# A recommender kernel with two interaction layers: other batch order, more steps through PSUM, exchanged operands in the last MLP run

### Which function is being tuned?

```python
e = stack([tbl_f[ids[:, f]] for f in range(39)], axis=1)     # B x 39 x 16
def cin(h, h0, W, b):                                        # W: 128 x (H*39)
    z = einsum('bhd,bmd->bhmd', h, h0).reshape(B, -1, 16)
    return relu(einsum('oc,bcd->bod', W, z) + b)
y0 = cin(e, e, W0, b0)                                       # layer 0
y1 = cin(y0[:, :64], e, W1, b1)                              # layer 1
f = sum(concat([y0[:, 64:], y1], 1), -1)                     # B x 192
h = relu(concat([f, dense_ctx], 1) @ W_top1 + b_top1)        # 208 -> 512
h = relu(h @ W_top2 + b_top2)                                # 512 -> 256
y = h @ W_top3                                               # 256 -> 1
```

### What does the change do?

The first five batches' lists put layer 1 of the batch ahead of layer 0 of the next (before, only the first list did). Splitting (three entries) and base (the fourth) of batches 2 to 7 move to other places. Layer 0 of batch 2 and the last two layer-1 steps of batches 2 and 3 take their rotations through PSUM, by the code eight steps more, and the DMA runs that only these used are dropped. Two gathers fewer go out at once; four wait for layer-0 matmuls. In the last MLP run layer 1 is rectified piece by piece, layer 2 has the hidden rows as stationary operand, the bias comes from a matmul with ones, VectorE does the rectifying and the last dot product, and a matmul with an identity turns the scores into a row. Six matmuls whose result is not used stand between these pieces. The diff, cut (the loads of the added constants, the renamed arguments and the first MLP run's unchanged part are left out):

```diff
...
-PREPARE = {1: ((0, 0), (0, 1), (0, 2), (0, LAG + 1)), 2: ((0, 8), (0, 9), (0, 10), (0, 10)),
-           3: ((1, 4), (1, 5), (1, 6), (1, 5)), 4: ((2, 0), (2, 1), (2, 2), (1, 11))}
-PREPARE.update({k: ((k - 3, 10), (k - 3, 11), (k - 3, 12), (k - 3, 8)) for k in range(5, NT)})
-AT_ONCE, AT_LAYER0 = 2 * PER_GROUP, 2
+PREPARE = {1: ((0, 0), (0, 1), (0, 2), (0, LAG + 1)), 2: ((0, 11), (0, 12), (0, 13), (0, 13)),
+           3: ((1, 5), (1, 6), (1, 7), (1, 7)), 4: ((2, 4), (2, 5), (2, 6), (2, 7)),
+           5: ((3, 3), (3, 4), (3, 5), (3, 5)), 6: ((3, 10), (3, 11), (3, 12), (3, 13))}
+PREPARE.update({k: ((k - 3, 11), (k - 3, 12), (k - 3, 13), (k - 3, 10)) for k in range(7, NT)})
+AT_ONCE = 2 * PER_GROUP - 2
 SUM_AT = 9
+KEEP_UP = [2, 2, 2]
+LATE_STEP = 8
 MLP_ROWS = [(0, 5 * BT), (5 * BT, B)]
 MLP_T, MLP_AT, MLP_LEAD = 6, [4, 8, 12], 2
...
 def steps_of(t):
-    return LAST_ORDER if t == NT - 1 else ORDER if t else FIRST_ORDER
+    return LAST_ORDER if t == NT - 1 else ORDER if t > 4 else FIRST_ORDER
 def schedule():
...
     return order
-def in_psum(t, layer):
-    return t == 0 or (t == 1 and layer == 0)
+def in_psum(t, layer, i):
+    return t == 0 or (t in (1, 2) and layer == 0) or (t in (2, 3) and layer == 1 and i >= LATE_STEP)
+def by_dma(t, j):
+    return t > 0 and not all(in_psum(t, 1, s // 2) for s in range(*RUNS[j]))
 def prepared_in(t, p, what):
...
             return t // 2 + t % 2
         def rots_in(t, j):
-            return run_sems[j][t % 2], 16 * nth(t)
+            return run_sems[j][t % 2], 16 * sum(by_dma(k, j) for k in range(t % 2, t + 1, 2))
         def rows_by_d(t):
             return rows[:, t, :].rearrange("p (j d) -> p d j", d=D)
...
             def rotations(t):
                 for j, (lo, hi) in enumerate(RUNS):
+                    if not by_dma(t, j):
+                        continue
                     if t >= 3:
                         sp.wait_ge(z_made, number[(t - 2, 1, (hi - 1) // 2)] + 1)
...
             for t in range(NT):
                 for j in range(PER_GROUP):
                     at = t * PER_GROUP + j
-                    if at >= AT_ONCE:
-                        pool.wait_ge(z_made, S0 + max(0, at - AT_ONCE - AT_LAYER0 + 1))
+                    k = at - AT_ONCE
+                    if 0 <= k < S0:
+                        pool.wait_ge(w_done, k + 1)
+                    elif k >= S0:
+                        pool.wait_ge(z_made, k + 1)
                     pool.indirect_dma_start(rows[:, t, j * D:(j + 1) * D], None, tables,
                                             bass.IndirectOffsetOnAxis(ap=idx[:, at:at + 1], axis=0))\
                         .then_inc(gathered[t], 16)
...
+                    pe.wait_ge(zeroed, 1)
+                    nc.tensor.matmul(last_out(), ones[:, :], bias_row[:, :], start=True, stop=False)
...
+            def keep_up(n):
+                for _ in range(n):
+                    nc.tensor.matmul(accs[0], sels[:, 0, :], ep[:, 0, :], start=True, stop=True)
+            def last_run():
+                lo, hi = MLP_ROWS[1]
+                n = hi - lo
+                pe.wait_ge(y0_out, 3 * NT)
+                keep_up(KEEP_UP[0])
+                pe.wait_ge(feat1_last, 1)
+                for m in range(N1 // 128):
+                    nc.tensor.matmul(mlp_out_of(1, 0, m), top1a[:, m * 128:(m + 1) * 128],
+                                     feats[:, 0, lo:hi], start=False, stop=True).then_inc(h1_done, 1)
+                keep_up(KEEP_UP[1])
+                for k in range(N1 // 128):
+                    pe.wait_ge(h1_made, 2 + k)
+                    row = nc.tensor.matmul(last_out(), hid1[:, k, 0:n], top2[:, k, :], start=False,
+                                           stop=k == N1 // 128 - 1)
+                row.then_inc(row_made, 1)
+                keep_up(KEEP_UP[2])
+                pe.wait_ge(last_made, 1)
+                nc.tensor.matmul(ps[0:1, 5, 0:n], last_score[:, :], identity[:, :], start=True, stop=True)\
+                    .then_inc(s_done, 1)
...
                     if t == MLP_T and p in MLP_AT:
                         if p == MLP_AT[0]:
                             mlp_first(0)
-                        mlp_layer(0, MLP_AT.index(p))
+                        mlp_layer(MLP_AT.index(p))
             for m in range(n - LAG, n):
-                if m == n - 1:
-                    mlp_first(1)
                 products(m)
-            for layer in range(3):
-                mlp_layer(1, layer)
+            mlp_first(1)
+            last_run()
         @block.scalar
         def _(act):
...
+            def last_hidden():
+                n = MLP_ROWS[1][1] - MLP_ROWS[1][0]
+                for m in range(N1 // 128):
+                    act.wait_ge(h1_done, 2 + m)
+                    nc.scalar.activation(hid1[:, m, 0:n], mlp_out_of(1, 0, m),
+                                         ACT.Relu, bias=biast1[:, m:m + 1]).then_inc(h1_made, 1)
+                lo, hi = MLP_ROWS[1]
+                act.wait_ge(s_done, 2)
+                nc.scalar.activation(score[:, lo:hi], ps[0:1, 5, 0:n], ACT.Copy).then_inc(s_made, 1)
...
             layer0_out(1)
             prepare(2)
+            layer1_out(0)
             base_out(2)
             copy_features(2)
-            layer1_out(0)
             prepare(3)
+            layer0_out(2)
             base_out(3)
             copy_features(3)
-            layer0_out(2)
+            layer1_out(1)
             prepare(4)
             base_out(4)
             copy_features(4)
-            layer1_out(1)
-            for t in range(2, NT):
-                if t + 3 < NT:
+            layer0_out(3)
+            layer1_out(2)
+            prepare(5)
+            base_out(5)
+            copy_features(5)
+            for t in range(3, NT):
+                if 6 <= t + 3 < NT:
                     prepare(t + 3)
                 if t == MLP_T:
                     dense_in(0)
-                    mlp_out(0, 0)
+                    mlp_out(0)
                 if t + 1 < NT:
                     layer0_out(t + 1)
-                if t + 3 < NT:
+                if 6 <= t + 3 < NT:
                     base_out(t + 3)
                     copy_features(t + 3)
                 if t == MLP_T:
-                    mlp_out(0, 1)
-                    mlp_out(0, 2)
+                    mlp_out(1)
+                    mlp_out(2)
                 if t == NT - 1:
                     dense_in(1)
                 layer1_out(t)
-            for layer in range(3):
-                mlp_out(1, layer)
+            last_hidden()
         @block.vector
         def _(dve):
...
                     if t == NT - 1 and p == 3:
                         last_sum(0)
             last_sum(1)
+            dve.wait_ge(row_made, 1)
+            dve.wait_ge(mlp_in, 16 * MLPS)
+            nc.vector.scalar_tensor_tensor(weighted[:, :], last_out(), 0.0, top3_row[:, :], ALU.max, ALU.mult,
+                                           accum_out=last_score[:, :]).then_inc(last_made, 1)
 def kernel(**inputs):
...
```

More of the change, by code:

```diff
@@ L104, in psum_users @@
         for p, (layer, i) in enumerate(steps_of(t)):
-            if in_psum(t + 1 - layer, layer):
+            if in_psum(t + 1 - layer, layer, i):
                 users.append(("step", n))
@@ L111, in psum_users, with dlrm_cin_program @@
     return users
-def dlrm_cin_program(nc, dense_t, ids, first_row, tables, w0_a, w0_b, b0, w1_all, b1, wt1, bt1, wt2, bt2, wt3,
-                     sel_bent, sel_slots, copies, out):
+def dlrm_cin_program(nc, dense_t, ids, first_row, tables, w0_a, w0_b, b0, w1_all, b1, wt1, bt1, wt2, bt2, wt3, bt2_row,
+                     wt3_row, unit, sel_bent, sel_slots, copies, out):
     f32, bf16, i32 = mybir.dt.float32, mybir.dt.bfloat16, mybir.dt.int32
@@ L119, in dlrm_cin_program @@
     number = {step: n for n, step in enumerate(order)}
-    psum_rank = {n: k for k, n in enumerate(n for n, (t, layer, _) in enumerate(order) if in_psum(t, layer))}
+    psum_rank = {n: k for k, n in enumerate(n for n, step in enumerate(order) if in_psum(*step))}
     users = psum_users()
@@ L145, in dlrm_cin_program @@
         top3 = sb("top3", [128, N2 // 128], f32)
+        last = MLP_ROWS[-1][1] - MLP_ROWS[-1][0]
+        ones = sb("ones", [1, last], f32)
+        bias_row = sb("bias_row", [1, N2], f32)
+        top3_row = sb("top3_row", [last, N2], f32)
+        weighted = sb("weighted", [last, N2], f32)
+        last_score = sb("last_score", [last, 1], f32)
+        identity = sb("identity", [last, last], f32)
         ids_in = sb("ids_in", [128, NT * PER_GROUP], i32)
@@ L172, in mlp_bank, with last_out @@
             if run:
-                return ps[:, (m, 4, 5)[layer], :]
+                return ps[:, (m, 4)[layer], :]
             return slot((f"mlp {layer}", run))[:, m // 2 if layer == 0 else 0, :]
+        def last_out():
+            return ps[0:last, 4, 0:N2]
         def mlp_out_of(run, layer, m):
@@ L219, in dlrm_cin_program @@
```

(55 more changed lines are left out.)

### Where does the old version spend its time?

How to read it: one execution, slowest core, us unless ns; L and a number is a source line. 1 busy time by engine, 2 the same in 40 slices (tenths; PEclk the granted TensorE clock), 3 DMA queues, 4 the chain that set the end, 5 groups by cost and what they waited for, 6 DMA issues and landing times.

```text
span 288.7 us, 1672 instructions; the slowest of 8 cores (277.4 to 288.7 us)
## 1 busy us (share of the span) xinstructions
PE 226.7 (79%) x554; PEld 100.4 (35%) x554; DVE 157.5 (55%) x151; ACT 44.6 (15%) x81; POOL 93.6 (32%) x84
## 2 busy tenths in 40 slices
PE   0009559928984790399799999999999999989966
PEld 0004224413331340134343444444344366434435
DVE  3125065433271970647776986797597676765010
ACT  1011041041001120300410131131020113000021
POOL 3877333412262773435488783000000000000000
PEclk9999959996979597589999999999999999999985
DMA  6705103798697289755675795586488000000000
GB/s 146 275 9 118 28 2 58 181 279 297 166 269 265 59 184 249 269 169 161 197 252 154 223 300 192 184 273 225 114 274 304 0 0 0 2 0 0 0 0 0
DMA packets 24471, 42.40 MB, mean 147 GB/s; under 512 B 3545, under 2 KB 5354, under 8 KB 24335
## 3 DMA queue, kind: packets, MB, share of 16 engines
q1 hardware_dynamic: 18676, 37.14, 40.8%
q10 hardware_dynamic: 3227, 4.50, 5.2%
q0 software_dynamic: 2560, 0.66, 3.8%
HBM read 39.49 MB, written 2.80 MB: 146 GB/s over the span
## 4 chain that ended last, share of the span: by engine, by line
PE 52%; DMA 15%; DVE 10%; issue 8%; POOL 6%; another core or an unknown queue 3%; ACT 3%; ACTq 1%; DVEq 0%
PE ps L322 46%; DMA rows<-tables,idx 10%; POOL rows L282 6%; DVE z L552 6%; DMA rots<-copies 3%; PE ps L360 2%; DVE ep L570 1%; ACTq L487 1%; DMA copies<-rots 1%; DMA first<-first_row 1%; ACT parts L412 1%; PE ps L353 1%; PE ps L301 1%; DVE feats L576 1%
## 5 line engine op out<-in xcount | busy, mean ns | idle before, releaser
L322 PE MATMUL ps<-z,w1s 128*128 128x512 f32 (+1 forms) x320 | 149.3, 614 | 6.8 <-DVE z L552 6.1
L282 POOL DMA_INDIRECT rows<-tables,idx x80 | 93.4, 1167 | 82.1 <-DVE z L552 63.9
L552 DVE TENSOR_TENSOR z<-rots,y 128x1024 f32<-128x1024 f32 x70 | 84.6, 1220 | 28.5 <-PE ps L322 27.9
L322 PEld LDWEIGHTS ps<-z,w1s 128*128 128x128 f32 (+1 forms) x320 | 61.8, 196 | 84.2 <-issue 74.1
L322 PE MATMUL ps<-z,w0s 117*128 117x512 f32 x112 | 56.1, 643 | 1.9 <-DVE z L552 1.9
L301 PE MATMUL ps<-ep,selb 128*128 128x512 bf16 x8 | 3.8, 481 | 47.8 <-DVE ep L570 26.4
L552 DVE TENSOR_TENSOR z<-rots 117x1024 f32<-117x1024 f32 (+1 forms) x24 | 26.1, 1089 | 16.2 <-PE ps L322 9.5
L322 PEld LDWEIGHTS ps<-z,w0s 117*128 117x128 f32 x112 | 22.6, 206 | 31.3 <-issue 28.1
L552 DVE TENSOR_TENSOR z<-ps,y 128x1024 f32<-128x1024 f32 x10 | 12.2, 1220 | 18.2 <-ACT y L441 10.4
L558 DVE TENSOR_TENSOR rest<-rows,parts 128x160 f32<-128x160 f32 x8 | 3.4, 422 | 30.8 <-ACT parts L412 30.8
L301 PEld LDWEIGHTS ps<-ep,selb 128*128 128x128 bf16 x8 | 0.8, 100 | 52.8 <-DVE z L552 29.2
(11 more groups left out here) (27 smaller groups left out, 47.9 us busy)
## 6 DMA issues: line engine op xcount, KB each, us to landing
rots<-copies SPq DMA_DIRECT2D x42, 768.0 KB, 5.8
rots<-copies SPq DMA_DIRECT2D x7, 256.0 KB
copies<-rots ACTq DMA_DIRECT2D x7, 234.0 KB
w1s<-w_all SPq DMA_DIRECT2D x1, 1280.0 KB
rows<-tables,idx POOLq DMA_INDIRECT x80
copies<-rots ACTq DMA_DIRECT2D x7, 156.0 KB
sels<-sel_slots ACTq DMA_DIRECT2D x1, 640.0 KB
top<-wt ACTq DMA_DIRECT2D x1, 512.0 KB
```

The lines of the kernel that those rows point to most:

```text
L282: pool.indirect_dma_start(rows[:, t, j * D:(j + 1) * D], None, tables, bass.IndirectOffsetOnAxis(ap=idx[:, at:at + 1], axis=0))\
L322: last = nc.tensor.matmul(accs[layer], weights, z[0:r, n % NZ, c, :], start=first_step and c == 0, stop=final and c == len(chunks(layer, i ...
L552: nc.vector.tensor_tensor(z[0:r, n % NZ, 0:w, :], operand, factor.unsqueeze(1).to_broadcast([r, w, COLS]), ALU.mult).then_inc(z_made, 1)
```

### How long did it take before?

| what | value |
|---|---|
| time, median of three | 291.24 us (290.67 to 291.6) |
| profiled execution | 290.47 us, span 288.7 us on the slowest core |
| spans of the eight cores | 277.4 to 288.7 us |
| TensorE matmul busy | 226.7 us (79%) |
| VectorE, GpSimd, ScalarE busy | 157.5, 93.6, 44.6 us |
| chain that ended last, TensorE share | 52% |
| chain, DMA share (gathered rows) | 15% (10%) |

### Did it help?

The kernel now needs 14.3% less time.

The changed kernel takes 250.09 us (median of six, 249.25 at the lowest) against 291.25 us: a ratio of 0.857, interval 0.852 to 0.862, or 41 us. The ratio is taken from the two of these six executions in which both dies ended within 1% of each other; in the other four, cores 4 to 7 ended later at a lower clock (0.93 in one of 264.07 us). The forecast was 265 us, 256 to 276.

What follows compares the result with a forecast made beforehand. TensorE was taken to bound the dense half from 145 to 277 us and late gathered rows to stop it before. Sum: 291.2 - 20 - 5 + 3.4 - 4 = 265.6 us; predicted 265 us, range 256 to 276.

Steps and rivals of the forecast that it cites:

- The waits for gathered rows: Before 145 us, TensorE stops of 6.1, 5.9 and 11.9 us, 24 in all, for late rows; 20 us come back.
- wait for copies: Layer 0 of batch 2 no longer waits for its copies; no size given.
- The clock: Clock 0.85 over 15.5 us of TensorE time behind the longest stop cost 2.3 us; with other stops, 5 us gained.
- Replications against copies: Eight steps more through PSUM, two matmuls each, at 0.43 us a step: 3.4 us added.
- The last MLP run: At the end, 16 short matmuls become eight, rectifying overlaps layer 1, one VectorE instruction replaces a layer: 4 us saved.
- The risk that was named: Copies of batches 3, 4 and 5 come late behind full DMA engines, some 10 us each: about 296 us; slower 0.03.
- the dense half: From 145 to 277 us TensorE hardly stops; only removed work would help, and the change takes none out.

### Why the prediction named the main cause and was 15 us short

The main cause is the places of the splitting. VectorE splits a batch's gathered rows into three bf16 parts at a fixed place of its list of steps; at the new places it runs on while a later batch's rows are under way, and TensorE with it. With the places of batches 2 to 4 alone put back, the changed kernel took 277.3 us instead of 250.1; 27 of the 41 us hang on them.

- **The waits for gathered rows.** The forecast read three stops of TensorE of 6.1, 5.9 and 11.9 us, 24 us in all, and gave 20 back, leaving 4 for batch 3 because only one more product was put in front of its split. This term was mis-sized. In the two stages with late rows TensorE's idle time fell from 6.1 + 21.8 to 0.4 + 1.6 us, 25.9 us, though most of what is left are two new waits of 0.8 us. Batch 3's stop went whole. So did two stops of 1.9 us that had no term: one at the split of batch 5, and one in front of layer 0 of batch 2, whose wait for copies the forecast named without a price. One step was enough for batch 3 because its rows came sooner: 2.65 us after its last gather began, against 5.56 us before and 7.31 us with the old places put back. At the new places that gather goes out ahead of the DMAs that read batch 2's copies (66.65 against 68.91 us). With the old layer order put back these rows took 8.99 us, and TensorE stopped for 4.1 us at that split, which is what the forecast had left. VectorE was late at that split as well, since it waits for replications in front of it (10.5 us in twelve pieces between 40 and 130 us): ScalarE, with the rows in hand, waited 3.0 us for VectorE.
- **The clock.** The forecast put 5 us on it, 2.3 of them behind the longest stop. In the same two stages the mean granted clock, a mix of the two levels 1.2 and 2.4 GHz, rose from 0.84 and 0.85 to 1.00 and 0.98. By the forecast's own reckoning, busy time times the missing share of clock, these stages lost 15.1 x 0.16 + 55.9 x 0.15 = 10.8 us before and 51.3 x 0.02 = 1.0 us after: some 10 us, twice the forecast. TensorE's busy time there fell by 6.9 us, with about 2.7 us of replications added and one base, about 1.1 us, moved out, so by this count the clock gave 8.5 us. Both are estimates. The error was to take the stretch behind one stop and guess the rest. The Trainium skill ("TensorE: Matmul & The Clock Gate", section "Loop structure matters more than you think") says that matmuls which follow a long DMA wait each time run cold, that is at the lower level; the trace agrees, with 0.84 and 0.85 where the stops are and 1.00 and 0.98 where they are gone.
- **The start, left out of the sum.** The forecast had no term for the gates, the waits that hold the first gathers back. With the new gates alone the kernel before took 286.2 us instead of 293.0; with the old gates alone put back the changed kernel took 254.1 instead of 250.1. With the old gates the first layer-0 output comes late on the cores of one die: in the profile before at 36.55 us on core 3 and at 31.30 us on core 4. TensorE then starts at the lower clock on core 3, 0.50: its next four product passes took 3.78 us there and 1.98 on core 4. Core 4 of the kernel before reached batch 1's layer 0 at 50.4 us, core 3 at 57.7; the changed kernel's slowest core reached it at 51.0. The profile before showed the late start as a wait of 13.1 us on ScalarE that it gives to no instruction of the core; the forecast read TensorE's waits for VectorE and passed over it. The trace's semaphore records name what came late: TensorE's own signals that its products are done. On core 3 those of the matmuls begun at 28.7, 30.4 and 31.3 us are recorded at 35.7, 36.4 and 36.5 us, on core 4 each 0.6 us after its matmul began. Why these signals come late under the old gates, and on one die only, stays open.
- **Replications against copies.** Right in size and sign: TensorE's busy time for replications rose from 11.7 to 15.1 us, 3.4 us as forecast (for fifteen matmuls, not sixteen: one of the eight steps has only one). With these steps put back to DMA the kernel is still 2 us slower (252.0 us), since layer 0 of batch 2 then stops TensorE for 5.9 us.
- **The last MLP run.** 4 us forecast; it fell from 11.8 to 7.8 us behind the last layer-1 output, although eight matmuls that took 0.9 us ahead of that output now stand behind it. The agreement is in part luck. The clock in this run rose from 0.58 to 1.00, which the forecast did not count: eight layer-1 matmuls that are the same in both kernels took 0.86 us instead of 1.89. No run separated the unused matmuls from the exchanged operands, so what each brings is open.
- **Not foreseen on the other side.** Layer 1 straight behind layer 1 makes TensorE wait 0.8 us for the accumulator, five times instead of once, 3.9 us in all. With the old layer order it is once again, but then the kernel takes 259.0 us, 9 us more, and TensorE stops at three other places: 3.0 us for the base of batch 2, 4.1 us at the split of batch 3 and 1.2 us for layer 0 of batch 3.
- **The risk that was named**, late copies of batches 3 to 5, cost TensorE nothing in the new order, though VectorE stood 4.9 us in front of layer 0 of batch 3. With the old order it stood 8.8 us there, and TensorE stopped for 1.2 of them.

By stage: forecast 20 + 5 - 3.4 = 21.6 us for the waits, measured 32.8, of which 5.9 us of the difference are idle time and 5.3 us busy time; forecast nothing for the start, measured 6.7; forecast nothing for the dense half, measured -3.0; end 4.0 as forecast. 11.2 + 6.7 - 3.0 = 14.9 us is nearly the whole miss. The new places of batches 5 to 7 stood in every run, so what they bring alone is not shown.

### What carries over to other kernels?

When a load's latency can't be shortened, move the place where its consumer first waits for it, and check each engine in turn: the consumer's backlog, and the backlog of the engine behind it, both count. Look also at what else moves with that place: here a later base sent its copies out behind the next gather instead of ahead of it. Add up the clock over whole stages that contain stops, not behind one stop. Read the longest wait of every engine on the slowest core, also one that no instruction of that core ends, and compare it with a core of the other die before calling a change of gates neutral.

### What did the runs show of the hardware?

- Where the gathers at the start do not wait for the first layer-0 matmuls, the first layer-0 output comes some 3 to 5 us later on the cores of one die: on cores 0 to 3 in the kernel before (34.7 to 36.6 against 30.2 to 31.7 us on cores 4 to 7) and again with only the gates put back (34.3 to 35.3 against 31.0 to 31.7). TensorE's semaphore signals are recorded up to 6 us after their matmuls there. On another chip it was cores 4 to 7 that ended late.
- A batch's rows land 2.2 us after its last gather begins at the start of the kernel before, and 5.6 to 9.0 us after it while copies move (8.22, 5.56 and 8.60 for batches 2 to 4 before, 7.96 and 7.31 for batches 2 and 3 with the old places, 8.99 for batch 3 with the old order, 8.23 for batch 4 after the change). For batch 3 after the change, whose gather went out ahead of the DMAs that read batch 2's copies, it was 2.65 us, at a DMA share of 0.53.
